# Recurrent attention and gated FFN on 8 cores: when one input block is loaded and where its splits stand

## The chip, the cores and the metric

One Trainium2 chip, 8 of its cores, all running the same program on different rows. The time is device microseconds of the slowest core. The clock of TensorE is shown as the granted share of full speed.

## What is computed

```python
xn = layernorm(x)                       # x: 2 x 2048 x 512, f32, no scale or bias
qf, kf = xn @ Wq.T, xn @ Wk.T           # rank 64
scores = einsum('hr,bir,bjr->bhij', ones(16, 64), qf, kf)   # the same for all 16 heads
attn = softmax(scores)
s = concat_heads(attn @ (xn @ Wv.T)) @ Wo.T
g = silu((silu(xn @ w_gate.T) * (xn @ w_up.T)) @ w_down.T)  # hidden 2048
return x + s * g
```

## The kernel before

Each core owns 512 rows (4 tiles of 128) of one batch and reads that batch's other 1536 rows as keys and values. Every f32 operand of a matmul is split in two parts, hi (ScalarE copies it to fp32r) and lo (DVE subtracts, line 766), and a product is three matmuls of 128 x 512: hi*hi, hi*lo, lo*hi.

The stages on TensorE: Wv and Wo are folded into one matrix; the core's own rows are turned; then 16 chunks of the FFN, one per 128 hidden units. Chunk c is gate(c), up(c) (12 matmuls each) and down(c-1) (12), in this order. Then comes the attention's product with p (L566) and the output product. All that prepares the attention runs beside the FFN.

Each engine's order is written out by hand. A table BESIDE has for each chunk four places, GATE, UP, DOWN and REST; `put(stage, indices, places)` shares a stage's indices out over the places, in equal groups, and each engine runs, at that place of its own chunk, the stages that it has a part in. In a chunk ScalarE runs: the GATE stages; silu(c); the split of the next gate weights; the UP stages; the split of the next up weights; the split of down; the DOWN stages; gated_hi(c), which waits for DVE's product; the REST stages. DVE runs: the GATE stages; scale_gate (L822); the lo part of the next gate weights; the UP stages; mul(c), the product of silu and up (L1001); lo parts of up and down; the DOWN stages; gated_lo(c); the REST stages. In the chunks named in HIGH_FIRST and LOW_FIRST the split of the next gate weights comes at the head.

Loads: gu_whole (gate and up weights of a chunk, 512 KB) and down_whole have two buffers each. SP issues, for each chunk, load_gu(c), which waits until up(c-2) is done, and load_down(c), which waits until down(c-2) is done (lines 269 to 275); in its queue load_gu(4) stands behind load_down(3), so gu(4) is issued when down(1) has ended, gu(5) when down(2) has.

The other rows' transposed x comes in three blocks xt (1 MB each) into two buffers xr. Blocks 1 and 2 are loaded by SP at the start; block 3 goes into block 1's buffer and is issued by ScalarE (load_x, L633) after keys(1). Each block is split in four parts (split_x 0 to 3, 4 to 7, 8 to 11, tiles xr_hi and xr_lo); keys(n) multiplies it on TensorE in 8 matmuls (L447), inside the named step after its third group of matmuls; DVE adds two halves (k_sum), and keys_split(n) splits the result. scores(j) begins in up(6) and needs all keys. split_xn(j) splits the tiles of centred x for the attention's product; tiles 0 to 7 are split beside the FFN.

Of the kernel before, what the change touches and what calls it, by code (L numbers as in the profile page):

```python
# [35 lines left out]
KD = DIM // P  # L36
# [13 lines left out]
GATE, UP, DOWN, REST = range(4)  # L50
# [6 lines left out]
def put(stage, indices, *places):  # L57

    each = -(-len(indices) // len(places))
    for n, i in enumerate(indices):  # L60
        BESIDE[places[n // each]].append((stage, i))
# [1 line left out]

put("stats", range(TT, TILES), (0, DOWN), (1, REST), (2, UP), (3, UP), (4, GATE), (5, UP))
put("own_split", [0], (1, REST))
put("load_x", [3], (3, GATE))
put("store_fold", range(2, KD), (0, GATE))
put("sum_wk", [0], (1, GATE))
put("split_x", range(KD), (0, REST), (1, GATE))
# [4 lines left out]
put("split_x", range(KD, 2 * KD), (2, REST), (3, GATE))  # L74
put("keys", [2], (3, DOWN))
put("keys_split", [2], (4, UP))
put("split_x", range(2 * KD, 3 * KD), (4, DOWN), (4, REST))
put("keys", [3], (5, UP))
put("keys_split", [3], (5, UP))
put("guess", [1], (5, DOWN))  # L80
put("scores", range(TILES), (6, UP), (6, DOWN), (7, GATE), (7, UP), (7, DOWN), (8, GATE), (8, UP), (8, DOWN))
put("find_max", [0], (8, REST))
# [3 lines left out]
put("exp", range(EXP_BESIDE), (EXP_AT, REST))  # L86
put("split_p", range(EXP_BESIDE), (EXP_AT + 1, REST), (EXP_AT + 2, REST))
XN_BESIDE = 8
put("split_xn", range(XN_BESIDE), (7, GATE), (8, GATE), (9, REST), (10, GATE), (10, DOWN), (11, GATE), (12, REST), (14, DOWN))


def build_program():
# [973 lines left out]
```

## Time and profile before

| | |
|---|---|
| median of 3 runs | 232.29 us (232.13 to 247.64) |
| the profiled execution, device time | 231.57 us |
| its span, first to last instruction | 230.0 us on the slowest core, 226.4 us on the fastest |
| TensorE busy | 221.3 us |
| DVE, ScalarE busy | 166.2 and 117.7 us |

The highest of the three runs was in a state in which the clock of cores is held lower, whatever the kernel. All views below are of the profiled execution. Times are microseconds from the span's start unless marked ns. A timeline row gives start, duration, engine, line, operation, output and inputs, and in brackets the engine's idle time before it with what ended it.

### The profile page before, as it was taken

What the parts mean: (1) busy time and instruction counts of PE and PEld (TensorE: products, weight loads), DVE (VectorE), ACT (ScalarE), POOL (GpSimd) and SP (SyncE); (2) the same over time, 40 slices, a digit from 0 to 9 for tenths busy, and PEclk for the clock granted to TensorE, in tenths of its full rate; (3) what the DMA queues carried; (4) which work ended last, traced back from release to release, by engine and by line L of the source; (5) the groups of instructions that cost most, each with busy time, mean ns of one, the idle gap of its engine ahead of it and who ended that gap; (6) DMA issues with size and microseconds to landing.
All of it is one profiled execution on the core that took longest, in us unless ns stands there. A gap on an engine that the chain in (4) does not pass through costs nothing.

```text
span 230.0 us, 3488 instructions; the slowest of 8 cores (226.4 to 230.0 us)
## 1 busy us (share of the span) xinstructions
PE 221.3 (96%) x990; PEld 182.7 (79%) x990; DVE 166.2 (72%) x300; ACT 117.7 (51%) x201; POOL 11.4 (5%) x35
## 2 busy tenths in 40 slices
PE   6899999999699999999999999999999999999994
PEld 6786888887588888888888788888878888888884
DVE  1588897695778679686998994479940799983255
ACT  3138936471464536666444553775535999802200
POOL 1027000000000034000000000000000000000000
PEclk9999999999899999999999999999999999999999
DMA  4999996927304032221303403421102800000013
GB/s 138 236 315 329 332 276 261 284 76 269 137 1 140 0 137 58 81 69 72 135 5 136 137 16 123 141 83 55 46 0 64 303 1 0 0 3 0 0 46 137
DMA packets 10050, 26.69 MB, mean 116 GB/s; under 512 B 944, under 2 KB 1712, under 8 KB 9392
## 3 DMA queue, kind: packets, MB, share of 16 engines
q1 hardware_dynamic: 9600, 25.17, 34.0%
q10 hardware_dynamic: 432, 1.31, 1.7%
q8 instruction: 8, 0.13, 0.2%
q14 instruction: 10, 0.08, 0.2%
HBM read 24.38 MB, written 2.10 MB: 115 GB/s over the span
## 4 chain that ended last, share of the span: by engine, by line
PE 85%; DMA 9%; DVE 2%; POOL 1%; issue 1%; SPq 1%; ACT 1%; DVEq 0%; ACTq 0%; POOLq 0%
PE ps L384 41%; PE ps L566 19%; PE ps L519 18%; DMA fold_whole<-wvo 4%; DMA gu_whole<-wgu 4%; PE ps L466 3%; PE ps L447 2%; PE ps L482 1%; POOL xn_whole L336 1%; DVE fold_lo L766 1%; PE ps L427 0%; SPq L278 0%; SPq L285 0%; DVE gu_lo L766 0%; PE ps L415 0%
## 5 line engine op out<-in xcount | busy, mean ns | idle before, releaser
L384 PE MATMUL ps<-xt_own,gu_hi 128*128 128x512 f32 x120 | 38.1, 399 | 2.1 <-DVE gu_lo L766 2.0
L519 PE MATMUL ps<-xt_own,gu_hi 128*128 128x512 f32 x128 | 39.7, 392 | 0.0
L766 DVE TENSOR_TENSOR gu_lo<-gu_whole,gu_hi 128x512 fp32r<-128x512 f32 x32 | 21.9, 684 | 18.5 <-ACT gu_hi L613 18.5
L384 PEld LDWEIGHTS ps<-xt_own,gu_hi 128*128 128x128 f32 x120 | 22.8, 192 | 7.6 <-issue 2.9
L731 ACT ACTIVATE silu<-silu 128x512 f32<-128x512 f32 x16 | 10.1, 632 | 35.7 <-DVE silu L822 35.7
L519 PEld LDWEIGHTS ps<-xt_own,gu_hi 128*128 128x128 f32 x128 | 24.2, 190 | 5.1
L613 ACT ACTIVATE gu_hi<-gu_whole 128x512 fp32r<-128x512 f32 x32 | 19.5, 622 | 13.5 <-DMA gu_whole<-wgu 13.5
L566 PE MATMUL ps<-p_hi,xn_hi 128*128 128x512 f32 x64 | 25.0, 390 | 0.3 <-issue 0.3
L519 PE MATMUL ps<-xt_own,gu_lo 128*128 128x512 f32 x64 | 24.9, 389 | 0.0
L384 PE MATMUL ps<-down_hi,gated_hi 128*128 128x512 f32 x64 | 24.9, 389 | 0.0
L566 PE MATMUL ps<-p_lo,xn_hi 128*128 128x512 f32 x64 | 24.9, 389 | 0.0
L566 PE MATMUL ps<-p_hi,xn_lo 128*128 128x512 f32 x64 | 24.9, 389 | 0.0
L384 PE MATMUL ps<-down_hi,gated_lo 128*128 128x512 f32 x64 | 24.9, 389 | 0.0
L384 PE MATMUL ps<-down_lo,gated_hi 128*128 128x512 f32 x64 | 24.9, 389 | 0.0
L384 PE MATMUL ps<-xt_own,gu_lo 128*128 128x512 f32 x60 | 24.0, 401 | 0.0
L933 DVE TENSOR_TENSOR p_sum<-p_sum,p_whole 128x512 f32<-128x512 f32 x15 | 10.3, 684 | 9.2 <-ACT p_whole L672 9.2
L566 PEld LDWEIGHTS ps<-p_hi,xn_hi 128*128 128x128 f32 x64 | 12.0, 188 | 3.2 <-issue 0.7
L519 PEld LDWEIGHTS ps<-xt_own,gu_lo 128*128 128x128 f32 x64 | 12.1, 189 | 2.6
L384 PEld LDWEIGHTS ps<-down_hi,gated_hi 128*128 128x128 f32 x64 | 12.0, 188 | 2.6
L384 PEld LDWEIGHTS ps<-down_hi,gated_lo 128*128 128x128 f32 x64 | 12.0, 188 | 2.5
L566 PEld LDWEIGHTS ps<-p_lo,xn_hi 128*128 128x128 f32 x64 | 12.0, 188 | 2.5
L384 PEld LDWEIGHTS ps<-down_lo,gated_hi 128*128 128x128 f32 x64 | 12.0, 188 | 2.5
(135 smaller groups left out, 391.3 us busy)
## 6 DMA issues: line engine op xcount, KB each, us to landing
gu_whole<-wgu SPq DMA_DIRECT2D x15, 512.0 KB, 4.3
down_whole<-wdown SPq DMA_DIRECT2D x16, 256.0 KB, 2.6
xn_whole<-x SPq DMA_DIRECT2D x3, 1024.0 KB, 9.9
xr_whole<-xt SPq DMA_DIRECT2D x2, 1024.0 KB, 18.2
fold_whole<-wvo SPq DMA_DIRECT2D x3, 512.0 KB, 9.2
xn_whole<-x SPq DMA_DIRECT2D x4, 256.0 KB, 10.3
fold_scratch<-fold_out SPq DMA_DIRECT2D x1, 1024.0 KB, 11.8
xr_whole<-xt ACTq DMA_DIRECT2D x1, 1024.0 KB, 8.4
```

The source lines that it names most:

```text
L336: nc.gpsimd.tensor_tensor(xn_whole[:, t, :], xn_whole[:, t, :], mv[:, t, 0:1].broadcast_to([P, DIM]), ALU.subtract).then_inc(centred_pool, 1)
L384: ins = mm(dst, stat(a), mov(b), start=(first and i == 0), stop=(last and i == 2))
L447: last = mm(ps[:, B_SIDE, :], wkk[:, k, :], (xr_hi, xr_lo)[b][n % 2][:, k, :], start=(k == 0 and b == HI), stop=(k == KD - 1 and b == LO))
L466: last = mm(ps[:, B_SIDE + j % 2, :], keys[:, j * P:(j + 1) * P], qs[:, h, :], start=(h == HI), stop=(h == LO))
L482: return mm(ps[:, GATE_BANK[0], :], (gu_hi, gu_lo)[a][0][:, 0, k, :], xt_own[:, b, k, :], start=first, stop=last)
L519: last = mm(ps[:, UP_BANK[c], :], (gu_hi, gu_lo)[a][c % 2][:, 1, k, :], xt_own[:, b, k, :], start=(k == 0 and i == 0), stop=(k == KD - 1 a ...
L566: last = mm(ps[:, B_AX + k, :], xn[a][:, j, k * P:(k + 1) * P], p[b][:, j, :], start=(j == 0 and i == 0), stop=(j == TILES - 1 and i == 2))
L613: return nc.scalar.activation(dst, src, ACT.Copy)
L731: nc.scalar.activation(silu[:, c % 2, :], silu[:, c % 2, :], ACT.Silu).then_inc(silu_done, 1)
L766: return nc.vector.tensor_tensor(dst, whole, first.bitcast(F32), ALU.subtract)
L933: nc.vector.tensor_tensor(p_sum[:], p_sum[:], p_whole[:, j, :], ALU.add).then_inc(summed, 1)
```

## The change

The load of block 3 moves from ScalarE's GATE place of chunk 3 to its REST place. Its last two splits move from the REST place of chunk 4 to the DOWN place, where the first two are. The split of keys(3) moves from UP to DOWN in chunk 5. The splits of xn 3, 4, 5 and 7 move: from (10, GATE), (10, DOWN), (11, GATE) and (14, DOWN) to (10, REST), (11, GATE), (11, REST) and (13, GATE).

```diff
-put("load_x", [3], (3, GATE))
+put("load_x", [3], (3, REST))
...
-put("split_x", range(2 * KD, 3 * KD), (4, DOWN), (4, REST))
+put("split_x", range(2 * KD, 3 * KD), (4, DOWN), (4, DOWN))
 put("keys", [3], (5, UP))
-put("keys_split", [3], (5, UP))
+put("keys_split", [3], (5, DOWN))
...
-put("split_xn", range(XN_BESIDE), (7, GATE), (8, GATE), (9, REST), (10, GATE), (10, DOWN), (11, GATE), (12, REST), (14, DOWN))
+put("split_xn", range(XN_BESIDE), (7, GATE), (8, GATE), (9, REST), (10, REST), (11, GATE), (11, REST), (12, REST), (13, GATE))
```

## Rows read from the trace of the kernel before

**Rows 1.** Span and mean granted TensorE clock of cores

```profile
core 1: 227.7 us, clock 1.000
...
core 4: 228.3 us, clock 1.000
...
core 7: 230.0 us, clock 0.993
```

**Rows 2.** The page, busy time of each engine, share of the span, instructions

```profile
PE 221.3 (96%) x990; PEld 182.7 (79%) x990; DVE 166.2 (72%) x300; ACT 117.7 (51%) x201; POOL 11.4 (5%) x35
```

**Rows 3.** Waits of TensorE, core 7: who waited for whom, total, times, longest

```profile
PE ps L384 <- DVE gu_lo L766: 2.0, 1, 2.0
...
PE ps L566 <- issue: 0.3, 1, 0.3
```

**Rows 4.** The chain in order of time, core 7: start, duration, what

```profile
45.22 1.81 PE ps L447 x8
...
48.20 9.73 DMA gu_whole<-wgu
...
67.01 5.44 PE ps L384 x24
```

**Rows 5.** Timeline of core 7, 48 to 60 us

```profile
48.81 0.63 ACT L613 ACTIVATE gated_hi<-gated_whole 128x512 fp32r<-128x512 f32 x1 [1.03 <-DVE gated_whole L1001]
...
49.05 0.34 ACTq L633 DMA_DIRECT2D xr_whole<-xt  x1
...
55.00 0.63 ACT L731 ACTIVATE silu<-silu 128x512 f32<-128x512 f32 x1 [2.78 <-DVE silu L822]
...
57.29 0.39 PE L384 MATMUL ps<-down_hi,gated_lo 128*128 128x512 f32 x1
...
58.01 1.15 ACT L613 ACTIVATE gu_hi<-gu_whole 128x512 fp32r<-128x512 f32 x2 [2.38 <-DMA gu_whole<-wgu]
58.17 0.38 SPq L271 DMA_DIRECT2D gu_whole<-wgu  x1
...
59.69 0.47 PE L384 MATMUL ps<-xt_own,gu_hi 128*128 128x512 f32 x1 [2.01 <-DVE gu_lo L766]
```

**Rows 6.** Tile gu_whole, core 7, the load issued at 58.17: issue to landing

```profile
DMA to landing us min/median/max: 4.3/4.3/4.3
```

**Rows 7.** Tile gu_whole, loads issued at 47.7: core 4, then core 6

```profile
DMA to landing us min/median/max: 10.0/10.0/10.0
...
DMA to landing us min/median/max: 7.9/7.9/7.9
```

**Rows 8.** Timeline of TensorE: core 4, then core 1 (two rows)

```profile
59.45 0.70 PE L384 MATMUL ps<-xt_own,gu_hi 128*128 128x512 f32 x2 [2.26 <-DVE gu_lo L766]
...
57.84 0.70 PE L384 MATMUL ps<-xt_own,gu_hi 128*128 128x512 f32 x2 [0.67 <-DVE gu_lo L766]
...
71.39 0.47 PE L447 MATMUL ps<-xr_hi,wkk 128*128 128x512 f32 x1 [0.35 <-DVE xr_lo L766]
```

**Rows 9.** Busy time by stretch, granted clock, DMA share, GB/s: gate(4), core 7, then 4

```profile
59.69:64.06 4.37, 4.37 (x13) 3.50 (x14) 4.37 (x8) 1.11 (x2) 0.00 (x0) 0.65 0.43 167
...
59.45:62.17 2.72, 2.72 (x12) 2.25 (x13) 2.72 (x6) 1.10 (x2) 0.00 (x0) 1.00 0.58 205
```

**Rows 10.** Timeline of ScalarE, core 6, 54 to 65 us

```profile
54.04 0.63 ACT L731 ACTIVATE silu<-silu 128x512 f32<-128x512 f32 x1 [2.77 <-DVE silu L822]
55.63 1.15 ACT L613 ACTIVATE gu_hi<-gu_whole 128x512 fp32r<-128x512 f32 x2 [0.96 <-DMA gu_whole<-wgu]
...
58.98 0.63 ACT L613 ACTIVATE gated_hi<-gated_whole 128x512 fp32r<-128x512 f32 x1 [1.20 <-DVE gated_whole L1001]
63.11 0.63 ACT L731 ACTIVATE silu<-silu 128x512 f32<-128x512 f32 x1 [3.49 <-DVE silu L822]
63.65 0.61 ACT L613 ACTIVATE gu_hi<-gu_whole 128x512 fp32r<-128x512 f32 x1
```

**Rows 11.** The page, DMA issues: count, KB each, us to landing

```profile
xr_whole<-xt ACTq DMA_DIRECT2D x1, 1024.0 KB, 8.4
```

**Rows 12.** Timeline of DVE, core 7, chunk 12

```profile
149.77 0.75 DVE L944 SCALAR_TENSOR_TENSOR xn_lo<-xn_whole,mv,xn_hi 128x512 fp32r<-128x512 f32 x1 [3.20 <-ACT xn_hi L684]
```

**Rows 13.** Busy time by stretch, core 7, columns as in rows 9

```profile
54.00:56.00 2.00, 2.00 (x11) 1.65 (x10) 0.91 (x2) 0.63 (x1) 0.00 (x0) 1.00 0.97 391
```

## The prediction

> **What bounds the kernel now.** I read the span and clock of every core first, since the time is that of the slowest core. Core 7 ends at 230.0 us at a mean clock of 0.993, and cores 0 and 3 look like it; the other five run at 0.999 or 1.000 and end at 228.3 us or earlier [rows 1]. TensorE is busy 96% of the span [rows 2], so matmuls set the time, and what can be won or lost is a pause of TensorE or a lower clock after one. The view of waits says where it pauses: on core 7 one wait of 2.0 us in the FFN, for DVE's gu_lo; ahead of the attention (L566) it is 0.3 us [rows 3].
>
> The chain in order of time and the timeline of core 7 place the 2.0 us. The load of gate and up weights for chunk 4, gu(4), is issued at 48.20 and takes 9.73 us, to 57.93 [rows 4]. ScalarE splits it at 58.01. TensorE, whose last matmul of down(2) ended at 57.29 + 0.39 = 57.68, begins gate(4) at 59.69 [rows 5], 1.76 us after the landing. Two transfers are under way together: gu(4) on SP's queue and, 0.85 us behind, xt block 3 (1 MB) on ScalarE's queue at 49.05 [rows 5]. The next load of the same size, gu(5), issued at 58.17, has no such neighbour and lands after 4.3 us [rows 6].
>
> On core 4 gu(4) took 10.0 us, on core 6 7.9 [rows 7]. What it may take without a wait: gate(4) could start at 57.68, 9.48 us after the issue; less the 1.76 that is 7.7. The excess is 9.7 - 7.7 = 2.0 on core 7 and 10.0 - 7.7 = 2.3 on core 4, and the waits of TensorE are 2.01 and 2.26 us [rows 5, 8]: one model holds over the cores.
>
> The wait costs twice on some. From 59.69 to 67.01, 7.32 us, core 7 ran gate(4) and up(4), 24 matmuls that elsewhere take 5.44 [rows 4]; the granted clock of gate(4) was 0.65, and on core 4, after a longer wait, 1.00 [rows 9]. The fall to the lower of the clock's two levels (1.2 against 2.4 GHz) cost 1.88 us. Since 2.0 us of idleness brought it and 2.3 did not, whether it comes is partly chance.
>
> **The change, part by part.** The load of block 3 moves in ScalarE's order from right behind gated_hi(2) (48.81, the issue at 49.05) to right behind gated_hi(3): exactly one chunk. SP's queue moves on in the same step: gu(4) is issued when down(1) ends, gu(5) when down(2) ends. So how far apart are gu(5) and the block now? gated_hi(3) waits for mul(3), and that for a chain from silu(3). On core 6 silu(3) starts at 54.04; the split of gu would follow 0.54 later if its data were there (as later on that core, 63.11 to 63.65); from that split (55.63) to gated_hi (58.98) it is 3.35 us [rows 10]; and from gated_hi to the issue 0.24 [rows 5]. The sum is 4.13 us. On core 7 silu(3) starts at 55.00 [rows 5], the block at 59.13, 0.96 us behind gu(5)'s 58.17; before it was 0.85. The head start grows by 0.1 us. It is the same collision, with gu(5) in gu(4)'s place.
>
> And gu(5) has less time. Chunk 3 holds gate, up and down and also keys(2), 8 matmuls of 1.81 us in all (as keys(1) at 45.22); chunk 4 has nothing beside its 36 matmuls, 36/24 x 5.44 = 8.16 us [rows 4]. Gate(5) is wanted at 57.68 + 8.16 = 65.84, 7.67 us after gu(5)'s issue; less 1.76 that leaves 5.9 us instead of 7.7.
>
> Removed, on core 7: the wait of 2.0 and 1.9 of low clock, 230.0 - 3.9 = 226.1. gu(4), now alone beside down(3), should land in about 4.3 us, at 52.5, and its split follows silu(3): 55.00 + 0.54, and 59.69 - 58.01 = 1.68 more to the matmul, 57.2, ahead of 57.68 by 0.5.
>
> Added: gu(5) takes what gu(4) took less 0.1 for the head start: 9.6 - 5.9 = 3.7 us of wait on core 7. After that I expect the clock to fall again, at the same 1.9. Bounds of gu(5)'s duration: 4.3 us [rows 6], no wait, and 10.0 [rows 7], 4.1 of wait; I take 9.6, the row under the nearest conditions. Bounds of the clock's cost: nothing (core 4), and two stretches, 3.8. Core 7: 226.1 + 3.7 + 1.9 = 231.7. Core 4: 228.3 - 2.3 + 4.0 = 230.0, and 231.9 if its clock falls. The span comes to 231.7.
>
> Block 3's four splits go together, ahead of gated_hi(4) on ScalarE and gated_lo(4) on DVE. One gated_lo stood ahead of the last two xr_lo, and on core 1 keys(3) waited 0.35 us for them [rows 8]; that goes: gain 0 to 0.35, none on core 7. gated_lo(4) comes 1.2 us later, covered by the 4.5 us of up(5) and keys(3) ahead of down(4); without that cover it would cost 1.2. When gu(5) is late, ScalarE and DVE stand behind it, but so does TensorE: from DVE's gu_lo to the end of the fourth xr_lo are nine operations of 0.6 to 0.7 us, about 5.7, and from gu_lo to keys(3) about 0.95 + 2.72 + 2.04 = 5.7. Cost 0 to 0.3, taken as 0. ScalarE reaches the block's first split some 11 us after its issue; it took 8.4 before [rows 11].
>
> keys_split(3) moves behind the next weight splits: one operation on each of the two engines, wanted first by scores(0) in up(6), most of a chunk off. Cost 0; without the cover 1.3.
>
> Of xn's splits 3, 4, 5 and 7 move by up to a chunk. DVE's idle time there covers them, as 3.20 us ahead of one xn_lo [rows 12]; split 7 leaves chunk 14, where DVE is close packed, for the head of 13. TensorE waited 0.3 us ahead of the attention [rows 3]: gain 0 to 0.3; if 13's head becomes late, a loss up to that operation, 0.7. I take a gain of 0.2.
>
> Span 231.7 - 0.2 = 231.5. The profiled run took 231.57 with a span of 230.0, 1.6 more; the median of the runs shown is 0.7 above that. 231.5 + 2.3 = **233.8 us**, against 232.29.
>
> **Rivals.** (a) gu(5) lands within 5.9 us and the collision is gone. For it: alone it needs 4.3, and its head start grows by 0.1. Against it: 0.96 us is far less than 4.3. The slowest is then core 1, 227.7 - 0.67 - 0.35 = 226.7 [rows 1, 8], and the time 229.0. (b) The load is delayed only by the block's own work. The fastest the queues moved was 391 GB/s [rows 13], 1.05 MB in 2.7 us: 4.3 + 2.7 = 7.0, 1.1 of wait, no fall of the clock, 226.7 + 1.1 + 2.3 = 230.1. Against it: 9.7 before. The Trainium skill, DMA: Bandwidth & Descriptors, under queues, rings and completion order, says that each DMA engine takes turns between the queues with work for it, so that a second issuing engine is no second path; by that rule alone the delay is the other load's work and the time (b)'s 230.1. The trace agrees that the two queues hinder each other (9.7 against 4.3 us), but by more than that work. (c) Slower than the bound: the block itself is late for keys(3). It decides from 11 us on; at 14 us TensorE waits 3 more in up(5), 236.8 to 237. For it: gu(6) and down(5) now join at 66 us. Against it: 8.4 before [rows 11].
>
> **How the numbers follow.** Forecast 0.62; (a) 0.19; (b) 0.13; (c) 0.06. The forecast's own range is 232.2 (gu(5) in 8 us) to 235.7 (the clock low for two stretches). The range reaches down to (a), 228.8 to 235.7; (c), half of (a) and a tail stay out. A measurement can tell about 2% here (227.6 and 236.9). Faster by that needs 1.4 us below (a): 0.03. Slower: (c) and the tail, 0.07. Within: 0.90.
>
> **What would show it.** gu(4) landing in under 5 us and gate(4) without a wait; the block's issue 0.5 to 1.0 us behind gu(5)'s; gu(5) taking 8 to 10 us; TensorE waiting 2 to 4 us for gu_lo at 65 to 66 us on every core; a clock under 1 right after, on more than three cores; keys(3) waiting 0.3 us at most. It is wrong if gu(5) lands within 6 us, or if the block comes over 1.5 us behind it.

## The result and the profile after

The changed kernel takes 228.79, 229.32 and 229.44 us in three executions against 232.13 to 232.50 before: a ratio of 0.987, 95% interval 0.984 to 0.989. It is faster by 1.3%, and the forecast of 233.8 was on the wrong side. In some executions, of both kernels, the chip holds the clock of two or more cores near 0.88 or lower and the time is 247 us or more; times, ratios and rows in this document are from executions and cores without that, and an experiment given without a time ran only with it.

The page of the changed kernel, its head and the busy times, and then its issues of DMA (count, KB each, us to landing); the second line answers [rows 2]:

```profile
span 227.9 us, 3488 instructions; the slowest of 8 cores (224.7 to 227.9 us)
...
PE 220.0 (97%) x990; PEld 181.1 (79%) x990; DVE 166.4 (73%) x300; ACT 117.7 (52%) x201; POOL 10.9 (5%) x35
...
gu_whole<-wgu SPq DMA_DIRECT2D x15, 512.0 KB, 5.0
...
xr_whole<-xt ACTq DMA_DIRECT2D x1, 1024.0 KB, 8.5
```

The block takes as long as before (8.5 us, [rows 11]), while in a place where it meets no gu load, 3.2 us ahead of gu(5), it takes 5.1 us on core 7 (below). So the two loads still hinder each other. Waits of TensorE on core 7 of the changed kernel, answering [rows 3]:

```profile
PE ps L415 <- ACT fold_hi L613: 1.3, 1, 1.3
PE ps L384 <- DVE silu L822: 0.9, 1, 0.9
PE ps L384 <- DVE gu_lo L766: 0.7, 1, 0.7
```

The wait for gu_lo has moved from gate(4) to gate(5) and shrunk from 2.0 to 0.7 us. A new one of 0.9 us, for silu, stands at gate(14). The timeline of core 7 and its chain, for [rows 4] and [rows 5]:

```profile
47.82 0.67 SPq L271 DMA_DIRECT2D gu_whole<-wgu  x1
...
54.19 0.63 ACT L731 ACTIVATE silu<-silu 128x512 f32<-128x512 f32 x1 [2.77 <-DVE silu L822]
...
57.80 0.38 SPq L271 DMA_DIRECT2D gu_whole<-wgu  x1
58.08 0.63 ACT L613 ACTIVATE gated_hi<-gated_whole 128x512 fp32r<-128x512 f32 x1 [0.71 <-DVE gated_whole L1001]
58.15 0.34 ACTq L633 DMA_DIRECT2D xr_whole<-xt  x1
...
66.17 0.47 PE L384 MATMUL ps<-xt_own,gu_hi 128*128 128x512 f32 x1 [0.71 <-DVE gu_lo L766]
```

```profile
57.80 6.61 DMA gu_whole<-wgu
66.17 3.01 PE ps L384 x12
```

The block is issued 0.35 us behind gu(5), closer than it was to gu(4), and yet gu(5) takes 6.61 us where gu(4) took 9.73. Gate(5)'s 12 matmuls take 3.0 us at a granted clock of 1.00, and no core of this execution shows a lower clock anywhere in the FFN. On the clock view the cores stand at

```profile
core 0: 226.6 us, clock 0.997
core 1: 224.7 us, clock 1.000
...
core 7: 227.9 us, clock 0.999
```

The 2.1 us that core 7 gained in its span: 2.0 for the wait at gate(4), 1.9 for the clock and 0.3 ahead of the attention are gone, 4.2 in all; 0.7 at gate(5), 0.9 at gate(14) and 0.5 more at L415 in the first stage (1.3 against 0.8 us, which the change does not touch) are given back. -4.2 + 2.1 = -2.1.

### The profile page after: what moved, and what is told of

Same layout as the page of the kernel before. It is cut to its first block, busy times and chain, and to the rows that moved or that the text cites. A ratio compares the mean times of both kernels' runs of the same rounds, so it can differ in the third digit from the quotient of the medians.

```text
span 227.9 us, 3488 instructions; the slowest of 8 cores (224.7 to 227.9 us)
## 1 busy us (share of the span) xinstructions
PE 220.0 (97%) x990; PEld 181.1 (79%) x990; DVE 166.4 (73%) x300; ACT 117.7 (52%) x201; POOL 10.9 (5%) x35
## 4 chain that ended last, share of the span: by engine, by line
PE 79%; DMA 10%; DVE 3%; issue 3%; ACT 2%; POOL 1%; SPq 1%; DVEq 0%; ACTq 0%; POOLq 0%
PE ps L384 36%; PE ps L566 19%; PE ps L519 16%; DMA gu_whole<-wgu 5%; DMA fold_whole<-wvo 4%; PE ps L466 3%; PE ps L447 2%; PE ps L482 1%; POOL xn_whole L336 1%; ACT L672 1%; DVE fold_lo L766 1%; DVE gu_lo L766 0%; ACT p_whole L672 0%; PE ps L427 0%; SPq L278 0%
## 5 line engine op out<-in xcount | busy, mean ns | idle before, releaser
L519 PE MATMUL ps<-xt_own,gu_hi 128*128 128x512 f32 x128 | 39.6, 391 | 0.0
L384 PE MATMUL ps<-xt_own,gu_hi 128*128 128x512 f32 x120 | 37.4, 393 | 1.6 <-DVE silu L822 0.9
L731 ACT ACTIVATE silu<-silu 128x512 f32<-128x512 f32 x16 | 10.1, 632 | 35.8 <-DVE silu L822 35.8
L519 PEld LDWEIGHTS ps<-xt_own,gu_hi 128*128 128x128 f32 x128 | 23.9, 188 | 5.3 <-issue 0.4
L384 PEld LDWEIGHTS ps<-xt_own,gu_hi 128*128 128x128 f32 x120 | 22.1, 188 | 7.4 <-issue 3.0
L519 PE MATMUL ps<-xt_own,gu_lo 128*128 128x512 f32 x64 | 25.0, 390 | 0.0
L384 PE MATMUL ps<-xt_own,gu_lo 128*128 128x512 f32 x60 | 23.4, 390 | 0.0
L933 DVE TENSOR_TENSOR p_sum<-p_sum,p_whole 128x512 f32<-128x512 f32 x15 | 10.3, 683 | 9.2 <-ACT p_whole L672 9.2
L566 PEld LDWEIGHTS ps<-p_hi,xn_lo 128*128 128x128 f32 x64 | 12.0, 188 | 2.5
```

Of the source, the lines that this page charges most:

```text
L384: ins = mm(dst, stat(a), mov(b), start=(first and i == 0), stop=(last and i == 2))
L519: last = mm(ps[:, UP_BANK[c], :], (gu_hi, gu_lo)[a][c % 2][:, 1, k, :], xt_own[:, b, k, :], start=(k == 0 and i == 0), stop=(k == KD - 1 a ...
L566: last = mm(ps[:, B_AX + k, :], xn[a][:, j, k * P:(k + 1) * P], p[b][:, j, :], start=(j == 0 and i == 0), stop=(j == TILES - 1 and i == 2))
L731: nc.scalar.activation(silu[:, c % 2, :], silu[:, c % 2, :], ACT.Silu).then_inc(silu_done, 1)
L933: nc.vector.tensor_tensor(p_sum[:], p_sum[:], p_whole[:, j, :], ALU.add).then_inc(summed, 1)
```

## The experiments

Two numbers are read from each core of each run: how long the weight load that the block meets takes to land, and the overlap, the end of SP's issue of the weights less the start of ScalarE's issue of the block. It is positive if ScalarE begins before SP has ended, also when ScalarE's issue is over by then. Before, on core 7: 48.20 + 1.35 - 49.05 = 0.50.

Each ratio is to the kernel before as it ran beside the experiment: 230.0 to 232.6 us in the first batch, 230.4 to 232.7 in the last. The changed kernel was not run again there; its mean of 229.2 against the first batch's 231.4 would be an estimated 0.990.

**The load alone.**

```diff
-put("load_x", [3], (3, GATE))
+put("load_x", [3], (3, REST))
```

> One part alone: only the load of block 3 moves, from the head of chunk 3 to its end; every split stays as before. If the load is all that matters (theory): gu(4) lands in 4.3 to 6 us and gate(4) starts without a wait; gu(5) lands in 3.5 to 6.6 us, a wait of 0 to 0.7 us at gate(5); time 228.8 to 229.5, that of the whole change, ratio about 0.987. If the re-placed splits carry part of it (rival): keys(3) waits for the last xr_lo (over 0.5 us) and the time is 229.8 to 230.5, above that of the whole change.

Ratio 0.995 (0.991 to 0.999), runs from 229.5 to 231.8 us around a median of 230.0 (a single one of 233.0 left out). gu(4) landed in 4.0 to 5.7 us and gu(5) in 3.6 to 6.8, as in the whole change. The rival is right in the rest: keys(3) waits 0.6 to 1.1 us on four cores. Waits of core 4, the slowest:

```profile
PE ps L447 <- DVE xr_lo L766: 1.1, 1, 1.1
PE ps L384 <- DVE gu_lo L766: 0.5, 1, 0.5
```

The block now lands a chunk later: on core 4 at 68.6 us. Its first two splits can only start then, and gated_lo(4) and the last two follow, until 72.5. Grouping all four ahead of gated_lo(4) takes one operation out of that row.

**The splits alone** (the changed kernel with the load back at (3, GATE)).

> The other part alone: all splits re-placed as in the changed kernel, the block's load at its old place. Theory (the load carries the gain): gu(4) takes 8 to 10 us, TensorE waits 0.2 to 2.3 us at gate(4), the clock falls on some cores, 231 to 232.5 us, no gain. Rival (the splits carry it): 229.5 or less.

Ratio 0.996 (0.993 to 0.998), 230.0 to 231.5 us. Each part alone gives about 0.5%, and neither gives what both do together. The forecast of no gain fell. Why the splits alone gain is open: in the profiled execution the collision at gate(4) was there on three cores only, but ten executions show the gain, and nothing ahead of 48 us differs from the kernel before. In that execution gu(4) took 10.1, 6.4, 5.6, 10.3, 4.4, 9.3, 7.4 and 4.5 us on cores 0 to 7. Timeline of core 0 and then core 4, each with gu(4)'s time to landing:

```profile
47.67 0.86 SPq L271 DMA_DIRECT2D gu_whole<-wgu  x1
48.15 0.34 ACTq L633 DMA_DIRECT2D xr_whole<-xt  x1
...
DMA to landing us min/median/max: 10.1/10.1/10.1
...
47.49 0.53 SPq L271 DMA_DIRECT2D gu_whole<-wgu  x1
47.88 0.34 ACTq L633 DMA_DIRECT2D xr_whole<-xt  x1
...
DMA to landing us min/median/max: 4.4/4.4/4.4
```

The block starts 0.48 and 0.39 us behind gu(4), and it is the load with the longer head start that is slow. What differs more is how long SP's own issue takes: 0.86 us, which ends 0.38 after ScalarE began, against 0.53, which ends 0.14 after.

**The block well ahead of gu(5).**

```diff
-put("load_x", [3], (3, REST))
+put("load_x", [3], (3, DOWN))   # ahead of keys(2)
```

> The changed kernel with the load of block 3 moved a little forward, from behind gated_hi(3) to ahead of k_low(2): about 56.3 us on ScalarE, some 1.4 us ahead of gu(5) instead of 0.3 to 0.9 us behind it. Theory (order decides: a weight load suffers when the block's packets are at the DMA engines before its own): gu(5) takes 7 to 9.5 us, TensorE waits 1 to 3.5 us for gu_lo at gate(5), the clock falls on some cores, 231 to 234 us. Rival (chunk 4 is simply a quiet place, or the cores fell out of step, and order does not matter): gu(5) lands in 3.5 to 6.6 us as in the changed kernel, 229 us.

228.4 to 229.1 us, ratio 0.987 (0.981 to 0.994); gu(5) landed in 4.7 to 6.1 us. Here my own number of 56.3 us failed. Timeline of core 7:

```profile
53.95 0.63 ACT L731 ACTIVATE silu<-silu 128x512 f32<-128x512 f32 x1 [2.77 <-DVE silu L822]
54.28 0.33 ACTq L633 DMA_DIRECT2D xr_whole<-xt  x1
54.48 1.14 ACT L613 ACTIVATE gu_hi<-gu_whole 128x512 fp32r<-128x512 f32 x2
...
57.50 0.38 SPq L271 DMA_DIRECT2D gu_whole<-wgu  x1
```

The issue stands behind three activations in the program (the splits of gate, up and down weights) and is made ahead of them all: 3.2 us ahead of gu(5) instead of 1.4. The block has landed (5.1 us) at 59.4, when gu(5)'s packets are only starting. So this run says that an early block does no harm, and nothing yet on one that comes just ahead.

**The block just ahead of gu(5).** The issue stands behind keys(2), whose k_low waits for TensorE:

```diff
 put("keys", [2], (3, DOWN))
+put("load_x", [3], (3, DOWN))
```

> The changed kernel with the block's load right behind k_low(2), so about 56.5 to 57.5 us, 0.5 to 1 us ahead of gu(5)'s issue (57.5 to 58.4) instead of behind it or 3.3 us ahead. The block's first packets then come 2.5 us later, together with gu(5)'s. Theory (what counts is whose packets are at the DMA engines first, which in chunk 3 was the block's because gu(4)'s own issue on SP is slow): gu(5) takes 7.5 to 10 us, TensorE waits 1.6 to 4 us for gu_lo at gate(5), the clock falls on some cores, 231 to 234 us. Rival (chunk 4 is harmless by itself): gu(5) takes 3.5 to 6.6 us as in the changed kernel, 229 us.

No time; the rows are of cores 0 and 1. Timeline of core 0:

```profile
56.73 0.34 ACTq L633 DMA_DIRECT2D xr_whole<-xt  x1
57.26 0.33 SPq L275 DMA_DIRECT2D down_whole<-wdown  x1
57.68 0.39 SPq L271 DMA_DIRECT2D gu_whole<-wgu  x1
...
67.86 0.70 PE L384 MATMUL ps<-xt_own,gu_hi 128*128 128x512 f32 x2 [2.51 <-DVE gu_lo L766]
```

gu(5) took 8.4 and 8.2 us and TensorE waited 2.5 and 2.3 for it. Chunk 4 is not harmless: with the block issued 0.95 us ahead of it gu(5) is late as gu(4) was, with the wait that the prediction's budget of 5.9 us gives (8.4 - 5.9 = 2.5).

**The block in chunk 3, but later** (the kernel before, its load moved behind the splits of that place).

```diff
-put("load_x", [3], (3, GATE))
 put("split_x", range(KD, 2 * KD), (2, REST), (3, GATE))
+put("load_x", [3], (3, GATE))
```

> The kernel before, with the load of block 3 still in chunk 3's head but behind that head's splits instead of ahead of them: about 51.3 us instead of 48.1 to 49.1, so some 3.4 us behind gu(4) instead of 0.4 to 0.9. Theory (order): gu(4)'s packets are through before the block's begin; gu(4) lands in 4.3 to 6 us, no wait at gate(4) and none of the falls of the clock; 228.8 to 229.8 us, as good as the change. Rival (what counts is the chunk, since gu(4) is slow at that place): gu(4) takes 8 us or more and the time stays at 232.

228.9 to 229.6 us, ratio 0.989 (0.981 to 0.997). The block came 2.1 to 2.3 us behind gu(4) (49.94 against 47.69 on core 7), not the 3.4 expected; gu(4) landed in 4.4 to 6.1 us and no core waited for gu_lo. The rival, that the chunk counts, falls. The load needs no new chunk, only some 1.5 us more distance.

**The block in gu(4)'s own queue.**

```diff
                 if c < BLOCKS:
                     load_x(c)
+                if c == 4:
+                    sp.wait_ge(keys_done, 1)
+                    sp.dma_start(xr_whole[1][:], xt[2]).then_inc(xr_loaded[1], 16)
```

> The kernel before, with block 3 issued by SP right behind gu(4), so in the same queue and about 0.9 us behind it; nothing else changed. Theory (order decides, not the amount of data under way): the engines take gu(4)'s packets first, gu(4) lands in 4.3 to 6 us with the same 1.75 MB in flight, no wait at gate(4), 228.8 to 229.8 us; block 3 lands by 57 us, ahead of gu(5). Rival (any second transfer at that time costs gu(4) its 5 us, by memory bandwidth): gu(4) takes 8 us or more, wait of about 2 us, 232.

228.8 to 229.8 us, ratio 0.989 (0.982 to 0.996). gu(4) landed in 4.2 to 7.5 us, 5.8 in the mean against 9.1 before, with the same bytes issued 0.6 to 1.3 us apart. That is up to 1.5 us slower than expected, but within the 7.7 that gate(4) allows; only core 3 waited for gu_lo, 0.2 us. The amount of data alone does not explain 8 to 10 us.

**gu(4) ahead of down(3)**, at the same moment, with the block in its old place.

```diff
-            for c in range(2, HC):
-                load_gu(c)
+            for c in range(2, HC):
+                if c != 4:
+                    load_gu(c)
...
+                if c == 3:
+                    sp.wait_ge(down_done, 2)
+                    load_gu(4)
                 load_down(c)
```

> The kernel before, with gu(4) issued by SP ahead of down(3) instead of behind it: both still when down(1) has ended, gu(4) at about 47.3 us instead of 47.7, and block 3 at its old place (48.1 to 49.1). So only the order on SP changes, by 0.4 us. Theory (a weight load is slow when ScalarE begins to issue the block before SP has ended its issue of the weights, and normal when it begins after): SP's issue of gu(4) ends at 47.7 to 48.7; on cores where the block's issue begins after that gu(4) takes 4 to 6.8 us and gate(4) waits for nothing; on cores where SP's issue is still slow enough to reach past it, 8 to 10 us. Rival (0.4 us of head start is nothing beside 8 us of transfers, and the 1 MB costs gu(4) its time wherever it starts within a microsecond of it): 8 to 10 us on all cores, time 232.

228.4 to 229.2 us, ratio 0.988 (0.983 to 0.993): as good as the change itself, from an exchange of two instructions. gu(4) took 3.2 to 5.9 us. Core 0:

```profile
48.46 0.33 SPq L271 DMA_DIRECT2D gu_whole<-wgu  x1
48.88 2.72 SPq L275 DMA_DIRECT2D down_whole<-wdown  x1
49.16 0.34 ACTq L637 DMA_DIRECT2D xr_whole<-xt  x1
...
DMA to landing us min/median/max: 5.1/5.1/5.1
```

gu(4)'s issue is now short (0.33 us on all eight) and over before the block's begins; the long issue has passed to down(3) (0.38 to 2.72 us), and gate(4) waits for nothing on any core. A slow issue of gu(4), which I had allowed for on some cores, did not arise.

**Is the xn load what makes gu(4)'s issue long?** xn's third block is loaded at 27 us instead of right behind gu(3).

```diff
-                if c < BLOCKS:
-                    load_x(c)
+                if c == 2:
+                    load_x(2)
+                    load_x(3)
```

> The kernel before, with the 1 MB load of rows 12 to 15 of x (xn, third block) issued by SP at 27 us beside the second instead of at 38.5 us behind gu(3); block 3 of xt stays where it was. If the 0.6 to 1.4 us that gu(4)'s issue takes on SP comes from that load just ahead of it in the queue (theory): gu(4)'s issue takes 0.38 us as all others do, its packets begin 1.5 us after the issue, ahead of the block's, gu(4) lands in 3.5 to 6.6 us, no wait at gate(4), about 229 us. Rival (the slow issue is not from that load): issue still 0.6 to 1.4 us, gu(4) 8 to 10 us, 232. In both gu(2) or gu(3) may come later than before.

No time; the rows are of cores 2, 3, 6 and 7. gu(4)'s issue took 1.60, 0.39, 1.35 and 0.38 us there. So the load is not the cause, or not the only one. The pattern held again: overlaps of 0.50 and 0.16 on cores 2 and 6 with landings of 9.9 and 6.1 us (core 6 with an issue of 1.35 us, so a long issue alone does no harm), and on cores 3 and 7, where ScalarE came 1.4 us after SP had ended, 4.8 and 5.5.

**All cores by overlap.** An ordinary table, worked out from the timelines and landings of the cores on which the block is issued by ScalarE and its issue begins at most 1.75 us from the end of SP's issue of the weights:

```
kernel                 load   overlap us        landing us    cores
before                 gu(4)   0.19 to  0.72    7.9 to 10.0   8
splits alone, 0 3 5    gu(4)   0.38 to  0.52    9.3 to 10.3   3
xn early, core 2       gu(4)   0.50             9.9           1
block just ahead       gu(5)   1.33 and 1.34    8.2 and 8.4   2
splits alone, others   gu(4)   0.14 to  0.18    4.4 to 7.4    5
xn early, 6 3 7        gu(4)   0.16 to -1.45    4.8 to 6.1    3
load alone             gu(5)   0.10 to -0.19    3.6 to 6.8    8
changed kernel         gu(5)   0.12 to -0.55    3.5 to 6.6    8
xn's splits back, 0-3  gu(5)   0.08 to -0.04    3.8 to 6.6    4
gu(4) ahead of down(3) gu(4)  -0.30 to -0.51    3.2 to 5.9    8
block later            gu(4)  -1.24 to -1.71    4.4 to 6.1    8
version to beat both   gu(5)  -1.25 to -1.68    3.1 to 4.0    8
```

A line at 0.18 to 0.19 us parts the 66: at or below 0.18, 7.4 us at most; from 0.19 on, 7.9 at least. It is a line drawn after the fact, and 14 more cores, at a mean clock under 0.89, blur it: there the block came 1.1 to 1.4 us ahead, and the weights took 6.1 to 8.6 us.

The packets in the same traces show the step behind it. A gu load is 128 packets of 4 KB, the block 128 of 8 KB. On the 13 cores of the table with 8.2 us or more, the block's first packet moves first on eleven, and on the other two 18 and 35 of gu's 128 are ahead of it. On the 53 others at least 72 are, also on core 6 of the kernel before (107, landing in 7.9). And gu's own first packet is late where it is slow: 1.7 to 4.5 us after the issue, against 0.9 to 2.5. So the load whose packets start first is served first, and once both run they share: on core 4 of the kernel before both begin after 51 us and land together, at 57.7 and 57.5. From 50 to 51 us the DMA engines of that core moved 4 GB/s with both loads issued, on core 6 320. So a part of the delay is not a full path but packets that do not move yet.

**The weights' load taken out of the race.** SP issues gu(c+1) ahead of down(c), when up(c-1) ends.

```diff
+            load_gu(2)
+            load_x(2)
+            sp.wait_ge(fold_copied, KD)
+            sp.dma_start(fold_dram, fold_out[:]).then_inc(fold_stored, 16)
             for c in range(2, HC):
-                load_gu(c)
...
+                if c + 1 < HC:
+                    load_gu(c + 1)
                 load_down(c)
+                if c == 2:
+                    load_x(3)
```

> The kernel before, with SP's order changed: load_gu(c+1) stands ahead of load_down(c), so gu(4) is issued when up(2) ends (about 43.3 us) instead of when down(1) does (47.8), 4.5 us earlier; block 3 stays at 48.1 to 49.1. By the budget of the prediction gu(4) may then take 7.7 + 4.5 = 12 us: no wait for gu_lo at gate(4) on any core and no fall of the clock, 228.5 to 229.5 us, whatever delays a load under way. If gu(4) still comes late (rival: it stands behind the 1 MB of xn in the same queue), a wait of over 0.5 us remains.

> The same kernel as e7_gu_first, for a time in a quiet state: the kernel before with load_gu(c+1) ahead of load_down(c) on SP. The undisturbed cores of e7 showed no wait for gu_lo and spans of 224.8 to 225.7 us. Theory: 227.5 to 229.0 us. Rival (the transfers now meet others and the gain is given back in the FFN's first chunks): 230 or more.

The first of the two runs gives four cores (spans 224.8 to 225.7 us), the second one time, 227.63, with spans of 224.4 to 226.1. No core waited for gu_lo. With a single time this has no interval.

**xn's splits back at their old places** in the changed kernel (the inverse of the diff's last line).

> The changed kernel with the splits of xn 3, 4, 5 and 7 back at their old places. Theory: split 7 at the head of chunk 13 is what makes TensorE wait 0.2 to 0.9 us for scale_gate (silu, L822) at gate(14) on five cores; with it back in chunk 14 these waits go, a wait of up to 0.7 ahead of the attention (gated_whole) returns, and the time is the same within 0.4 us, 228.8 to 229.4. Rival (the xn splits carry a part of the gain): 229.8 to 230.5.

No time; the rows are of cores 0 to 3. The silu wait is gone there, 0.8, 0.5, 0.3 and 0.2 us stand ahead of the attention instead, and the spans are 226.0 to 227.4 us (changed kernel, same cores: 224.7 to 226.6, on another chip). The move exchanges one wait for another. The largest new one, core 7 of the changed kernel:

```profile
148.31 0.68 DVE L766 TENSOR_TENSOR gu_lo<-gu_whole,gu_hi 128x512 fp32r<-128x512 f32 x1
148.91 0.74 DVE L944 SCALAR_TENSOR_TENSOR xn_lo<-xn_whole,mv,xn_hi 128x512 fp32r<-128x512 f32 x1
149.58 0.68 DVE L822 TENSOR_TENSOR silu<-ps,rstd_row 128x512 f32<-128x512 f32 x1
150.18 1.28 DVE L923 TENSOR_TENSOR p_whole<-p_whole,max_row 128x512 f32<-128x512 f32 x2
...
150.40 0.70 PE L384 MATMUL ps<-xt_own,gu_hi 128*128 128x512 f32 x2 [0.87 <-DVE silu L822]
```

Split 7 of xn, 0.67 us from start to start, stands straight ahead of the operation that gate(14) waits for. But the expectation above read the other cores wrongly. Only core 6 (0.2 us) waits at gate(14) too; on cores 0, 3, 4 and 6 the silu wait of 0.7, 0.5, 0.2 and 0.4 us is at gate(12), behind the xn split in chunk 11's head. Core 0:

```profile
131.64 0.75 DVE L944 SCALAR_TENSOR_TENSOR xn_lo<-xn_whole,mv,xn_hi 128x512 fp32r<-128x512 f32 x1
132.31 0.68 DVE L822 TENSOR_TENSOR silu<-ps,rstd_row 128x512 f32<-128x512 f32 x1
...
133.13 0.70 PE L384 MATMUL ps<-xt_own,gu_hi 128*128 128x512 f32 x2 [0.66 <-DVE silu L822]
```

A split stands in that place before the change as well, and the wait is seen there too: 0.2 us on core 1 of the kernel before, 0.5 on core 1 of the block later.

**A version to beat both:** the changed kernel with SP's new order, the block ahead of keys(2), and split 7 in chunk 13's UP place.

> A version meant to beat both: the changed kernel with SP's order of e10 (gu(c+1) ahead of down(c)), the block's load of e2 (ahead of k_low(2)), and split 7 of xn in chunk 13's UP place instead of its head. Theory: no wait for gu_lo, none for the scaled gate at gate(14), at most 0.3 us ahead of the attention; 227.0 to 228.5 us. Rival (what is left is not in these waits): no better than e2, 228.8.

226.61, 226.66 and 227.51 us, ratio to the kernel before 0.980 (0.975 to 0.984). Its clock view, then the waits of TensorE on its slowest core (core 3, 225.1 us), all of them in the first 20 us:

```profile
core 0: 224.7 us, clock 0.999
...
core 5: 224.3 us, clock 0.999
...
core 7: 224.9 us, clock 0.997
```

```profile
PE ps L543 <- POOL eps_col L322: 1.4, 1, 1.4
PE ps L429 <- POOL xn_whole L338: 0.5, 2, 0.4
PE ps L400 <- DVE fold_hi L961: 0.3, 1, 0.3
```

Three things were changed at once, so their shares are not separated.

## Why the prediction was wrong

**What bounds the kernel, and what the wait costs:** right. No wait at gate(4) and no fall of the clock, and the slowest core came down from 230.0.

**Where the block's issue would stand:** right in kind, too large in size. Expected 0.5 to 1.0 us behind gu(5) and 0.96 on core 7; found 0.26 to 0.93, under 0.5 on five cores, and 0.35 on core 7. The head start did not grow by 0.1 us, it shrank by 0.5, which should have made gu(5) later still. gu(4) came in 4.3 us on core 7, as expected.

**The budget of 5.9 us for gu(5):** right. Its landing in 6.6 us on cores 2, 5 and 7 gave waits of 0.7 us each; 6.2 on core 0 gave 0.3; on the block just ahead, 8.4 gave 2.5.

**"It is the same collision, with gu(5) in gu(4)'s place"; "gu(5) takes what gu(4) took less 0.1":** this step failed. gu(5) took 3.5 to 6.6 us, not 9.6, and the 3.7 us of wait and 1.9 of low clock that rest on it were 0.7 and 0 on core 7. I compared the two issues by their starts, 0.85 against 0.96 us apart, and took that for the whole condition. The timeline of the kernel before has a row that the argument left out:

```profile
48.20 1.35 SPq L271 DMA_DIRECT2D gu_whole<-wgu  x1
```

SP needs 1.35 us for this issue (0.64 to 1.35 over the eight cores) and 0.38 for gu(5)'s [rows 5]. Measured from the end of SP's issue, the block began 0.50 us too early at gu(4) and at gu(5) 0.03 us too early. The experiments bear this out from both sides: the same chunk with a later block or an earlier gu(4) is quick, the next chunk with a block just ahead is slow. In packets: on core 7 gu(4)'s first moved 4.2 us after its issue and 1.1 us behind the block's first; gu(5)'s moved after 1.5 us, and 81 of its 128 were ahead of the block's first.

**The clock's fall of 1.9 us after a new wait:** it did not come; the wait was 0.7 us at most. The runs add that waits of 2.3 and 2.5 us (block just ahead, cores 1 and 0) and 2.1 (xn early, core 2) left the clock at 1.00, while 2.4 and 2.5 (splits alone, cores 0 and 3) brought it down to 0.993 over the span. The length of the wait does not tell which it will be.

**The splits of block 3:** right in direction (gain 0 to 0.35), too small in size. With the load moved and the splits left, keys(3) waits up to 1.1 us. Even with them core 6 waits 0.7 us there, where I had allowed 0.3.

**xn's splits:** I took a gain of 0.2 within -0.7 to +0.3. On five cores TensorE waits 0.2, 0.5, 0.6 (in two waits), 0.7 and 0.9 us for silu; at gate(14), where the prediction looked for a loss of up to 0.7, it is 0.9 on core 7 and 0.2 on core 6, the rest is at gate(12). Against it stand up to 0.7 us gained ahead of the attention.

**The rivals:** (a), gu(5) within 5.9 us, was the case on four cores; on the others it came at 6.2 to 6.6. Its 229.0 us is what was measured (228.8 to 229.4), in part by luck: it had the slowest span at 226.7, the profile has 227.9, and (a) added 2.3 us from span to time where the profiled execution needed 1.5. (b) had the size: 4.3 plus the block's own 2.7 is 7.0, and 6.6 was the most seen. But its 391 GB/s was the rate of a stretch of 2 us; from 57.15 to 66.17 us core 7 of the changed kernel moved 204 GB/s. The Trainium skill says under "Issuing engines are not separate DMA queues" (DMA: Bandwidth & Descriptors) that loads begun by different engines run on the same DMA engines and interleave, and that a second issuing engine saves only issue time. The trace agrees: the packets of both loads move in the same microseconds, and 3.5 to 6.6 us for gu(5) fit such sharing. The 8 to 10 us do not follow from that sharing alone, as gu's packets also begin late.

What stays open: why SP's second issue at 48 us is long (0.38 to 1.6 us) when the same pair of issues at 38 and 58 us takes 0.38; and why gu's first packet comes so late when the block's issue falls into SP's. That the order of the two loads decides is shown by moving either of them, and by the packets; that it is set by the end of SP's issue rests on the table.

## What to carry to other kernels

When two queues issue loads within a microsecond, read both rows whole, start and duration, and ask whose packets move first; here the distance of the starts said little. Let the urgent load be the first that its engine issues after a wait (0.33 us here, where the second took up to 1.6), and give it its wait as early as its buffer allows: here an exchange of two instructions on SP gave as much as moving the load by a chunk. A split placed straight ahead of the operation that TensorE waits for can cost its full length where that engine runs late: 0.67 of the 0.87 us at gate(14) on core 7.

## What the hardware showed that I had not expected

A DMA issue on ScalarE was made ahead of three activations that stand before it in the program: at 54.28 us, 0.2 us ahead of the first. Put behind k_low, which waits for TensorE, it came at 56.73 on another core. An issue on SP that takes 0.33 us when it comes first took up to 2.72 us as the second of a pair (down(3), core 0). And 0.14 against 0.38 us of overlap of two issues is the difference between 4.4 and 10.1 us of landing for half a megabyte.
